# Compact projection of queries and keys, and row copies by DMA, in an attention and mixture-of-experts kernel

## The chip, the cores and the metric

The kernel runs on one core of a Trainium2 chip. The metric is the device time of one execution in microseconds (us). PE is TensorE, DVE is VectorE, ACT is ScalarE, POOL is GpSimd, and SP is the sync engine, which here only issues DMAs.

## What is computed

One layer on 64 sequences of 128 tokens of width 128, each with a context of 120 rows: cross-attention with 16 heads of 8 channels and a residual, then a mixture of 8 experts (two per token, hidden width 512) with a residual.

```python
q = (layernorm(x) @ Wq + bq)            # (64, 128, 128) -> 16 heads of 8
k = (ctx @ Wk + bk); v = (ctx @ Wv + bv)  # (64, 120, 128)
score = einsum('bhqd,bhkd->bhqk', q, k) / sqrt(8)
score = where(mask, -1e30, score)
x = x + einsum('bhqk,bhkd->bhqd', softmax(score), v) @ Wo + bo
probs = softmax(layernorm(x) @ Wr.T); two best experts of 8, weights not renormalised
x = x + sum over the two of weight * (gelu(layernorm(x) @ W1 + b1) @ W2 + b2)
```

## The kernel before

The work has an attention stage and an expert stage. The attention stage runs over 32 chunks of two sequences in slots: slot s holds the softmax part of chunk s, the first part of chunk s+1, the loads and transposes of chunks s+2 to s+4, and the tail and routing of chunks s-1 and s-2. Each engine has its own list of instructions, run in order; semaphores are the only link between them. The slots are written out at both ends and looped in between. The expert stage (39 tiles of 512 rows through W1 and W2, then the sum) starts when routing is done.

Scores are computed in full precision by splitting: a value is kept as a high and a low half in fp32r. The head dimension is 8, so a group of four heads (j = 0 to 3) shares the 128 partitions, 32 rows each: three times 8 rows with high or low halves, in an order that differs between queries and keys so that their products add up, and a few rows for the mask and the maximum. To get this layout, `project` (L1080) multiplies with weights that are already padded to it: four units u, two groups of heads each; two units for keys, two for queries, 8 matmuls of 256 columns each, 32 in a chunk (L1098 to L1104). For each unit `halve` (L953) on ACT writes the part that is to be subtracted into `part`, and `unsplit` (L591) on DVE subtracts it from PSUM, which gives the rows of `ks` or `qs` with high and low halves.

Scores are computed twice. `by_query` (L1132, 8 units per chunk) gives scores with queries on partitions; `best` (L603) on DVE takes their maxima `mx`. The maxima are transposed (L1254), negated and split into `negm` (L782, L784; the semaphore is `nm_split`). `by_key` (L1141, 8 units) gives the scores with keys on partitions and the negated maximum added through two rows of `qb`; ACT takes the exponential (`exponentials`, L964) and `weigh` (L1151) multiplies with the values. Both need a block operand with four heads apart: `kb` and `qb` are zero outside their diagonal blocks, and SP copies each head's 32 rows of `ks` and `qs` into its block: four DMAs for `kb` and four for `qb` (L338 to L347). After `nm_split`, two more DMAs put `negm` into rows 24 and 25 of `qb` (L353); `by_key` 0 of the next slot waits for them (`mrow`, L1145).

On PE a slot runs `project` 0 and 1 of chunk s+1, the head transposes of s-1, `by_key` 0 and 1, and then eight steps t with `weigh` t and `by_key` t+2; steps 0 and 1 add `project` 2 and 3, step 1 adds the values of s+1 and the transposes of s+2, steps 2 to 5 add two `by_query` each, step 7 the transpose of the maxima. On SP a slot issues the mask row (L327), the loads of x for s+4 (L283) and of the context for s+3 (L299), the `kb` and `qb` copies of s+1 and the two `negm` copies of s+1, in this order. `xcTh` and `xcTl`, the transposed input in halves, are made by POOL (L478, L480). In the expert stage `kb` and `qb[0]` hold weight tiles and hidden values.

## Time and profile before

| what | value |
|---|---|
| median of 3 runs | 1071.29 us (1067.43 to 1073.36) |
| profiled execution | 1068.33 us |
| its span in the profile | 1066.6 us |
| mean granted TensorE clock | 0.924 of full speed |
| busy: PE, DVE, ACT, POOL | 830.0, 777.7, 539.5, 485.5 us |
| DMA | 138.82 MB, mean 130 GB/s |

The profile gives the busy time of every engine, a timeline of instructions with what ended the idle time before each, groups of instructions by line, the issues of every DMA queue and a chain of work that ended last. The time of an execution is its span and a little more around it. Busy shares are averages over both stages, so a statement on one stage has to be read from that stage.

### The profile page before, as it was taken

Reading aid. Unit: us, or ns where it says so; the run is one execution under the profiler, and the core shown is the slowest. Engines: PE = TensorE matmul, PEld = TensorE weight load, DVE = VectorE, ACT = ScalarE, POOL = GpSimd, SP = SyncE. Lnnn points to the kernel's source line nnn. Section 1 sums busy time; section 2 is a strip of 40 time slices with the busy share of each in tenths; the row PEclk is TensorE's granted clock in tenths of the full one; section 3 lists DMA queues with packets and bytes.
Section 4 is the critical chain, followed back from the end, with each engine's and each line's share of the span. In section 5 each row is a group of like instructions: output and inputs, shape, how many; then the busy total and the mean of one; then the engine's idle time right before and its main releaser. Section 6 shows DMA issues by size and latency. Waiting matters only on the chain.

```text
span 1066.6 us, 23998 instructions
## 1 busy us (share of the span) xinstructions
PE 830.0 (78%) x5926; PEld 583.3 (55%) x5926; DVE 777.7 (73%) x2536; ACT 539.5 (51%) x1001; POOL 485.5 (46%) x705
## 2 busy tenths in 40 slices
PE   0587989898989989898998888148888888889700
PEld 0455666665656666565666654036666666666500
DVE  8865888888888888888888876626566656556535
ACT  1143555455555545455555443047677777777500
POOL 6222334343433435343343553704666666666620
PEclk9878999999999999999999986569999999999955
DMA  1234324233332423233232444466656666666359
GB/s 46 53 103 126 99 74 104 62 97 79 92 85 72 105 60 101 75 96 81 76 102 66 148 139 131 137 202 197 204 184 211 198 215 201 208 190 196 119 160 312
DMA packets 154719, 138.82 MB, mean 130 GB/s; under 512 B 25743, under 2 KB 122364, under 8 KB 153661
## 3 DMA queue, kind: packets, MB, share of 16 engines
q1 hardware_dynamic: 137148, 117.15, 38.9%
q0 software_dynamic: 9088, 17.07, 4.6%
q10 hardware_dynamic: 8448, 4.20, 1.3%
q8 instruction: 14, 0.23, 0.1%
q14 instruction: 21, 0.16, 0.0%
HBM read 72.61 MB, written 33.92 MB: 100 GB/s over the span
## 4 chain that ended last, share of the span: by engine, by line
PE 36%; DVE 22%; issue 15%; DMA 11%; SPq 7%; POOL 5%; ACT 3%; DVEq 1%; POOLq 1%; ACTq 0%
DVE mx L606 6%; DMA b2tile<-bsb 5%; PE bank L1148 5%; POOL yd L536 4%; PE bank L1158 4%; PE bank L1138 3%; DVE vyy L623 3%; PE bank L1098 3%; PE bank L1121 2%; PE bank L1100 2%; PE bank L1099 2%; DMA wsp<-yd 2%; DMA kb<-ks 2%; DVE rows L709 1%; PE bank L1262 1%
## 5 line engine op out<-in xcount | busy, mean ns | idle before, releaser
L536 POOL DMA_INDIRECT yd<-vs,idn x156 | 163.2, 1046 | 107.0 <-DVE vs L914 69.6
L504 POOL DMA_INDIRECT xd<-rows,posi x128 | 126.3, 987 | 159.1 <-DVE posi L685 123.5
L969 ACT ACTIVATE pt<-bank 120x512 f32<-120x512 f32 x256 | 145.6, 596 | 103.9 <-PE bank L1148 103.2
L894 DVE TENSOR_TENSOR qb<-hid,qb 128x512 fp32r<-128x512 f32 x156 | 108.2, 693 | 114.2 <-ACT hid L1054 114.0
L606 DVE TENSOR_REDUCE mx<-bank 128x4 f32<-128x480 f32 x256 | 161.0, 650 | 11.9 <-PE bank L1138 11.9
L1051 ACT ACTIVATE qb<-bank,b1tile 128x512 fp32r<-128x512 f32 x156 | 107.6, 690 | 77.2 <-PE bank L1313 71.1
L1138 PE MATMUL bank<-kb,qs 128*128 128x480 f32 x256 | 104.6, 454 | 46.1 <-DVE mx L606 33.7
L1148 PE MATMUL bank<-qb,ks 128*120 128x512 f32 x256 | 122.5, 499 | 5.7 <-DMA qb<-negm 5.5
L1158 PE MATMUL bank<-pt,vs 120*32 120x128 f32 x2048 | 113.5, 295 | 3.5 <-ACT pt L969 1.4
L1054 ACT ACTIVATE hid<-bank,b1tile 128x512 f32<-128x512 f32 x156 | 106.4, 682 | 0.0
L1138 PEld LDWEIGHTS bank<-kb,qs 128*128 128x128 f32 x256 | 48.7, 200 | 88.0 <-DVE mx L606 66.7
L1296 PE MATMUL bank<-qb,kb 128*128 128x512 f32 x156 | 71.5, 458 | 30.6 <-DMA b2tile<-bsb 25.3
L494 POOL TENSOR_SCALAR rows<-rows 128x256 f32<-128x256 f32 x32 | 13.1, 409 | 142.3 <-DVE rows L709 142.3
L962 ACT ACTIVATE part<-bank,rowselq 128x512 fp32r<-128x512 f32 x64 | 44.0, 687 | 60.9 <-PE bank L1104 60.9
L1148 PEld LDWEIGHTS bank<-qb,ks 128*120 128x120 f32 x256 | 45.1, 186 | 51.9 <-issue 33.9
L1158 PEld LDWEIGHTS bank<-pt,vs 120*32 120x32 f32 x2048 | 41.4, 111 | 51.8 <-issue 22.6
L601 DVE TENSOR_TENSOR qs<-bank,part 128x512 fp32r<-128x512 f32 x64 | 44.3, 691 | 33.9 <-ACT part L962 31.9
L962 ACT ACTIVATE part<-bank,rowselk 128x480 fp32r<-128x480 f32 x64 | 42.3, 662 | 46.7 <-PE bank L1102 45.7
L1311 PE MATMUL bank<-kb 128*128 128x512 f32 x156 | 63.0, 404 | 1.7 <-DMA b1tile<-bsb 1.6
L1313 PE MATMUL bank<-kb 128*128 128x512 f32 x156 | 62.3, 400 | 0.0
L1312 PE MATMUL bank<-kb 128*128 128x512 f32 x156 | 61.9, 397 | 0.0
L1299 PE MATMUL bank<-qb,kb 128*128 128x512 f32 x156 | 61.8, 396 | 0.0
(192 smaller groups left out, 2043.0 us busy)
## 6 DMA issues: line engine op xcount, KB each, us to landing
kb<-wd SPq DMA_DIRECT2D x78, 512.0 KB
qb<-qs SPq DMA_DIRECT2D x128, 128.0 KB, 2.4
kb<-ks SPq DMA_DIRECT2D x128, 120.0 KB
rows<-xd SPq DMA_DIRECT2D x39, 264.0 KB, 2.7
wd<-wsp SPq DMA_DIRECT2D x8, 1024.0 KB, 4.9
xres<-in_x SPq DMA_DIRECT2D x32, 128.0 KB, 2.2
hid<-in_L_ffn_W SPq DMA_DIRECT2D x16, 256.0 KB, 5.3
pt<-yd SPq DMA_DIRECT2D x16, 256.0 KB, 5.9
```

Source lines behind the costliest of these rows:

```text
L504: g.indirect_dma_start(xd, bass.IndirectOffsetOnAxis(ap=posi[r.parity][:, bk:bk + 1], axis=0), rows[r.parity][:, bk // 2, bk % 2, :], None ...
L536: g.indirect_dma_start(yd, bass.IndirectOffsetOnAxis(ap=idn[k][:, j:j + 1], axis=0), yrow[k][:, j, :], None, bounds_check=2 * NTOK - 1, oo ...
L606: v.tensor_reduce(mx[:, b, gg, :], wide[(4 + u) % 3][:, 0:J * KL].rearrange("p (j k) -> p j k", j=J), op=ALU.max, axis=AX.X).then_inc(w_fr ...
L894: v.tensor_tensor(hhl[:, 1, c, :], hid[:, c % 2, :], hhl[:, 0, c, :], ALU.subtract).then_inc(h_lo, 1)
L962: a.activation(dst, src, ACT.Identity, scale=rowsel[1 - u // 2][:, 0:1]).then_inc(w_part, 1)
L969: a.activation(pt[t % NP][:].rearrange("p j q -> p (j q)"), scores[t % 2][0:KL, :], ACT.Exp, scale=SCALE).then_inc(exp_done, 1)
L1051: a.activation(hhl[:, 0, c, :], bank[c][:, :], ACT.Gelu, bias=bias).then_inc(h_hi, 1)
L1054: a.activation(hid[:, c % 2, :], bank[c][:, :], ACT.Gelu, bias=bias).then_inc(h_val, 1)
L1138: t_.matmul(wide[(4 + u) % 3][:, 0:J * KL].rearrange("p (j k) -> p j k", j=J), qs[c.parity][:, b, g, :], kb[c.parity][:, g, :, b * KL:(b + ...
L1148: t_.matmul(scores[t % 2][0:KL, :].rearrange("p (j q) -> p j q", j=J), ks[s.parity][:, g, b * KL:(b + 1) * KL], qb[s.parity][:, b, g, :, : ...
L1158: last = t_.matmul(heads[R * j:R * j + R, g * S:(g + 1) * S], vs[s.parity][:, b, G * g + j, :], pt[t % NP][:, j, :], start=True, stop=True ...
L1296: t_.matmul(y[:, :], w[:, 0, 1, cs], hhl[:, 0, c, :], start=c == 0, stop=False)
```

## The change

`project` now runs once per chunk, two slots ahead (chunk s+2 in slot s, step 4), with the weights in their own order: 8 matmuls of 256 columns, queries into one half of a PSUM bank and keys into the other. `upper_qk` on ACT copies the bank as high halves into `comp`, `lower_qk` on DVE subtracts these from the bank, for the low halves. `comp` holds four parts of 128 rows by 256 columns. SP then copies rows from it: for each of three kinds of row and each of four groups, one DMA moves 32 rows of queries and keys into every fourth partition of `dense` (12 DMAs of 64 KB); a DMA from DRAM puts the mask into row 31 of each 32. Once these have landed, four DMAs of 256 KB copy `dense` into the diagonal blocks of `blk`, which holds queries and keys side by side. `by_query` and `by_key` read `dense` and `blk` instead of `qs`, `ks`, `qb`, `kb`. `negm` goes into rows 3 and 7 with four DMAs in place of two. The PSUM banks of `by_query` are handed round with the projection as a ninth unit (`unit_free`). The padded weights and biases, `part`, `qs`, `ks`, `qb`, `kb` and `augx` go; two memsets and four multiplications on DVE prepare `dense` once.

```diff
+    MSK, MHI, MLO = 31, 3, 7
+    KIND = 4
+    UNITS, PROJ = 9, 5
     NCH = B // 2
     HC = HID // P
...
-        ks = [sb(f"ks{k}", [P, G, K2], F32R) for k in range(2)]
-        qb = [sb(f"qb{k}", [P, 2, G, J, S], F32R) for k in range(2)]
-        kb = [sb(f"kb{k}", [P, G, J, K2], F32R) for k in range(2)]
+        comp = sb("comp", [P, 4, KW], F32R)
+        dense = [sb(f"dense{k}", [P, G, 2, KW], F32R) for k in range(2)]
+        blk = [sb(f"blk{k}", [P, G, J, 2, KW], F32R) for k in range(2)]
         vs_all = [sb(f"vs{k}", [P, 2, H, R]) for k in range(2)]
         vs = [v[0:KL] for v in vs_all]
...
-
-                    c = s + 2
-                    if n is None or n >= 0:
-                        sp.wait_ge(w_full, s.count(12, 4))
-                    if n is not None and n < 0:
-                        sp.wait_ge(prep, 1)
-                    sp.dma_start(augx[c.parity][2:3, 0:K2].bitcast(F32).rearrange("a (b k) -> a b k", b=2),
-                                 maskd.bitcast(F32)[bass.ds(c.count(2), 2), :].rearrange("(a b) k -> a b k", a=1)).then_inc(mask_row[c.parity], 16)
                 if exists(n, 4):
...
+                if exists(n, 2):
+
+                    c = s + 2
+                    k = c.parity
+                    if n is None or n >= 0:
+                        sp.wait_ge(b_full, s.count(8, 8))
+                    else:
+                        sp.wait_ge(drow_set, 4)
+                    sp.dma_start(dense[k][MSK:P:R, :, 1, 0:K2].bitcast(F32),
+                                 maskd.bitcast(F32)[bass.ds(c.count(2), 2), :].rearrange("(a c b) k -> a c (b k)", a=1, c=1)
+                                 .to_broadcast([J, G, K2])).then_inc(drow[k], 16)
+                    sp.wait_ge(comp_lo, c.count(1, 1))
+                    for part, src in enumerate((comp[:, 1:4:2, :], comp[:, 1:3, :], comp[:, 0:4:3, :])):
+                        for g in range(G):
+                            sp.dma_start(dense[k][part:P:KIND, g].bitcast(F32),
+                                         src[R * g:R * g + R].bitcast(F32)).then_inc(drow[k], 16)
+                    sp.wait_ge(drow[k], c.uses(16 * (1 + 3 * G)))
+                    if n is not None and n < 0:
+                        sp.wait_ge(pool_done, 2)
+                    for j in range(J):
+                        sp.dma_start(blk[k][R * j:R * j + R, :, j].bitcast(F32).rearrange("p g w n -> p g (w n)"),
+                                     dense[k][R * j:R * j + R].bitcast(F32).rearrange("p g w n -> p g (w n)")).then_inc(blks[k], 16)
                 if exists(n, 1):
                     c = s + 1
-                    for ready, dense, blocks, done in ((2, ks, kb, kblk), (4, qs, qb, qblk)):
-
-                        sp.wait_ge(w_free, c.count(12, ready))
-                        if n is not None and n < 1:
-                            sp.wait_ge(pool_done, 4)
-                        for j in range(J):
-                            src, dst = (x[c.parity][R * j:R * j + R] for x in (dense, blocks))
-                            if blocks is qb:
-                                src, dst = src.rearrange("p b g q -> p (b g) q"), dst.rearrange("p b g j q -> p (b g) j q")
-                            sp.dma_start(dst[:, :, j, :].bitcast(F32), src.bitcast(F32)).then_inc(done[c.parity], 16)
-
                     sp.wait_ge(nm_split, c.count(2, 2))
-                    sp.wait_ge(qblk[c.parity], c.uses(64))
-                    for half in range(2):
-                        row = MHI + half
-                        sp.dma_start(qb[c.parity][row:row + 1].rearrange("a b g j q -> a (b g j) q").bitcast(F32),
-                                     negm[c.parity][:, half, :].bitcast(F32)).then_inc(mrow[c.parity], 16)
+                    for half, row in enumerate((MHI, MLO)):
+                        for b in range(2):
+                            sp.dma_start(blk[c.parity][row:row + 1, :, :, 0, b * S:(b + 1) * S].bitcast(F32).rearrange("a g j q -> a (g j) q"),
+                                         negm[c.parity][b * G * J:(b + 1) * G * J, half, :].bitcast(F32)).then_inc(mrow[c.parity], 16)
...
-                def unsplit(u):
-
...
-                    v.tensor_tensor(*views, ALU.subtract).then_inc(w_free, 1)
+                def lower_qk():
+                    if not exists(n, 2):
+                        return
+
+                    f = s + 2
+                    dve.wait_ge(comp_hi, f.count(1, 1))
+                    v.tensor_tensor(comp[:, 0:4:2, :], wide[PROJ % 3][:, :].rearrange("p (w n) -> p w n", w=2),
+                                    comp[:, 1:4:2, :], ALU.subtract).then_inc(comp_lo, 1)
 
                 def best(u):
                     b, gg = divmod(u, G)
-                    dve.wait_ge(w_full, c.count(12, 5 + u))
-                    v.tensor_reduce(mx[:, b, gg, :], wide[(4 + u) % 3][:, 0:J * KL].rearrange("p (j k) -> p j k", j=J),
+                    i = u + (u >= PROJ)
+                    dve.wait_ge(w_full, c.count(UNITS, u + 2 + (u >= PROJ and exists(n, 2))))
+                    v.tensor_reduce(mx[:, b, gg, :], wide[i % 3][:, 0:J * KL].rearrange("p (j k) -> p j k", j=J),
                                     op=ALU.max, axis=AX.X).then_inc(w_free, 1)
 
...
                 for u in range(8):
+                    if u == PROJ:
+                        lower_qk()
...
+                put(v.memset(dense[k][:].bitcast(F32), 1.0))
...
+                v.tensor_scalar(dense[k][:, :, 0], dense[k][:, :, 0].bitcast(F32), rowsel[0][:, 0:1], MASKED, ALU.mult, ALU.mult).then_inc(drow_set, 1)
+                v.tensor_scalar(dense[k][:, :, 1], dense[k][:, :, 1].bitcast(F32), rowsel[1][:, 0:1], None, ALU.mult).then_inc(drow_set, 1)
...
-            def halve(c, u, n):
-
...
-                dst, src = (w[:, 0:2 * width].rearrange("p (g n) -> p g n", g=2)[:, :, 0:used] for w in (part[u % 2], wide[u % 3]))
-                a.activation(dst, src, ACT.Identity, scale=rowsel[1 - u // 2][:, 0:1]).then_inc(w_part, 1)
+            def upper_qk(s, n):
+                f = s + 2
+                if n == -2:
+                    act.wait_ge(w_full, 1)
+                else:
+                    act.wait_ge(w_full, (s + 1).count(UNITS, PROJ + 2))
+                    act.wait_ge(drow[1 - f.parity], (s + 1).uses(16 * (1 + 3 * G)))
+                a.activation(comp[:, 1:4:2, :], wide[PROJ % 3][:, :].rearrange("p (w n) -> p w n", w=2), ACT.Copy).then_inc(comp_hi, 1)
...
-                    if t in (1, 2) and exists(n, 1):
-                        halve(c, t + 1, n)
                     if t == 4 and exists(n, 0):
                         take_heads(s, 0, n)
+                    if t == 4 and exists(n, 2):
+                        upper_qk(s, n)
...
-            def project(c, u, n):
-
-                k = c.parity
-                halves, cols, am = (((wk3, slice(N2, N2 + KW), aug[1]), (wq3, slice(0, N2), aug[0]))[u // 2])
-                width = (KW, N2)[u // 2]
-                if n == -1 and u == 0:
+            def unit_free(s, i, n):
+
+                if i >= 3:
+                    if i - 3 != PROJ:
+                        pe.wait_ge(w_free, (s + 1).count(2 * G, i - 2 - (i - 3 > PROJ)))
+                    elif exists(n, 2):
+                        pe.wait_ge(comp_lo, s.count(1, 3))
+                    else:
+                        pe.wait_ge(w_free, (s + 1).count(2 * G, i - 5))
+                elif n != -1:
+                    pe.wait_ge(w_free, s.count(2 * G, i + 6))
+                elif i == PROJ % 3:
+                    pe.wait_ge(comp_lo, 1)
+
+            def project(s, n):
+
+                f = s + 2
+                k = f.parity
+                if n == -2:
                     pe.wait_ge(prep, 1)
...
-                    t_.matmul(dst, hi, xcTh[k][:, cols], start=True, stop=False)
-                    t_.matmul(dst, hi, xcTl[k][:, cols], start=False, stop=False)
-                    t_.matmul(dst, lo, xcTh[k][:, cols], start=False, stop=False)
-                    if u < 2:
-                        last = t_.matmul(dst, am[:, g].rearrange("p j r -> p (j r)"), augx[k][:, :], start=False, stop=True)
-                    else:
-                        last = t_.matmul(dst, am[:, g].rearrange("p j r -> p (j r)"), ones2[:, :], start=False, stop=True)
+                else:
+                    unit_free(s, PROJ, n)
+                pe.wait_ge(hl_done, f.count(1, 1))
+                for (hi, lo), cols, bias in ((wq2, slice(0, N2), aug[0]), (wk2, slice(N2, N2 + KW), aug[1])):
+                    dst = wide[PROJ % 3][:, cols]
+                    t_.matmul(dst, hi[:, :], xcTh[k][:, cols], start=True, stop=False)
+                    t_.matmul(dst, hi[:, :], xcTl[k][:, cols], start=False, stop=False)
+                    t_.matmul(dst, lo[:, :], xcTh[k][:, cols], start=False, stop=False)
+                    last = t_.matmul(dst, bias[:, :], ones2[:, :], start=False, stop=True)
                 last.then_inc(w_full, 1)
...
-            def by_query(c, u, n):
-
+            def by_query(s, u, n):
+
+                c = s + 1
                 b, g = divmod(u, G)
+                i = u + (u >= PROJ)
                 if u == 0:
-                    pe.wait_ge(kblk[c.parity], c.uses(64))
-                pe.wait_ge(w_free, c.count(12, 4 + max(u - 2, 0)))
-                t_.matmul(wide[(4 + u) % 3][:, 0:J * KL].rearrange("p (j k) -> p j k", j=J), qs[c.parity][:, b, g, :],
-                          kb[c.parity][:, g, :, b * KL:(b + 1) * KL], start=True, stop=True).then_inc(w_full, 1)
+                    pe.wait_ge(blks[c.parity], c.uses(64))
+                unit_free(s, i, n)
+                t_.matmul(wide[i % 3][:, 0:J * KL].rearrange("p (j k) -> p j k", j=J), dense[c.parity][:, g, 0, b * S:(b + 1) * S],
+                          blk[c.parity][:, g, :, 1, b * KL:(b + 1) * KL], start=True, stop=True).then_inc(w_full, 1)
 
             def by_key(s, t, n):
 
                 b, g = divmod(t, G)
                 if t == 0:
-                    pe.wait_ge(mrow[s.parity], s.uses(32))
+                    pe.wait_ge(mrow[s.parity], s.uses(64))
                 if n != 0 or t >= 2:
                     pe.wait_ge(exp_done, s.count(8, t - 1))
-                t_.matmul(scores[t % 2][0:KL, :].rearrange("p (j q) -> p j q", j=J), ks[s.parity][:, g, b * KL:(b + 1) * KL],
-                          qb[s.parity][:, b, g, :, :], start=True, stop=True).then_inc(b_full, 1)
+                t_.matmul(scores[t % 2][0:KL, :].rearrange("p (j q) -> p j q", j=J), dense[s.parity][:, g, 1, b * KL:(b + 1) * KL],
+                          blk[s.parity][:, g, :, 0, b * S:(b + 1) * S], start=True, stop=True).then_inc(b_full, 1)
...
-                if exists(n, 1):
-                    project(c, 0, n)
...
-                if exists(n, 1):
-                    project(c, 1, n)
...
-                    if exists(n, 1) and t in (0, 1):
-                        project(c, t + 2, n)
-                        if t == 1:
-                            values(c, n)
+                    if exists(n, 1) and t == 1:
+                        values(c, n)
...
-                    if exists(n, 1) and 2 <= t < 6:
-                        by_query(c, 2 * t - 4, n)
-                        by_query(c, 2 * t - 3, n)
+                    if exists(n, 1) and t >= 2:
+                        for u in ((0, 1), (2, 3), (4,), (5, 6), (7,), ())[t - 2]:
+                            by_query(s, u, n)
+                    if exists(n, 2) and t == 4:
+                        project(s, n)
...
```

## Rows read from the trace of the kernel before

**Rows 1.** The page, part 1: busy time, share of the span, instructions.

```profile
...
PE 830.0 (78%) x5926; PEld 583.3 (55%) x5926; DVE 777.7 (73%) x2536; ACT 539.5 (51%) x1001; POOL 485.5 (46%) x705
...
```

**Rows 2.** Timeline of PE, 249 to 268: start, length, engine, line, what, count.

```profile
...
251.10 0.72 PE L1148 MATMUL bank<-qb,ks 128*120 128x512 f32 x2
...
253.04 0.28 PE L1098 MATMUL bank<-xcTh,wqhi 128*128 128x256 f32 x1
253.15 0.28 PE L1099 MATMUL bank<-xcTl,wqhi 128*128 128x256 f32 x1
...
262.72 0.49 PE L1148 MATMUL bank<-qb,ks 128*120 128x512 f32 x1
...
265.95 0.28 PE L1254 MATMUL bank<-ident,mx 128*32 128x128 f32 x1 [0.30 <-DVE mx L606]
...
```

**Rows 3.** Timeline of all engines, 261 to 277.

```profile
...
266.58 0.28 DVE L784 SCALAR_TENSOR_TENSOR negm<-bank,negm 32x128 fp32r<-32x128 f32 x1
...
269.79 0.72 PE L1148 MATMUL bank<-qb,ks 128*120 128x512 f32 x2 [0.24 <-DMA qb<-negm]
...
276.99 1.28 POOL L480 TENSOR_TENSOR xcTl<-xcT,xcTh 128x512 fp32r<-128x512 f32 x1 [0.16 <-POOL xcTh L478]
...
```

**Rows 4.** Timeline of SP's issues, 229 to 330.

```profile
...
250.02 0.24 SPq L327 DMA_DIRECT2D augx<-maskd  x1
...
266.98 1.20 SPq L353 DMA_DIRECT2D qb<-negm  x2
...
270.83 2.65 SPq L347 DMA_DIRECT2D kb<-ks  x4
275.96 2.57 SPq L347 DMA_DIRECT2D qb<-qs  x4
285.46 1.20 SPq L353 DMA_DIRECT2D qb<-negm  x2
...
```

**Rows 5.** The chain that ended last, 260 to 330.

```profile
...
267.58 2.16 DMA qb<-negm
...
```

**Rows 6.** One line's issues, L347 from 200 to 500: min/median/max ns, and landing.

```profile
...
L347 SPq DMA_DIRECT2D kb<-ks x64: 593/616/664, 215.1 to 496.2; - x64
...
DMA to landing us min/median/max: 2.3/2.4/2.5
...
```

**Rows 7.** Groups by line and shape, 120 to 520: busy us, mean ns | idle before.

```profile
...
L601 DVE TENSOR_TENSOR qs<-bank,part 128x512 fp32r<-128x512 f32 x44 | 30.4, 691 | 18.2 <-ACT part L962 16.4 <-issue 1.8
L962 ACT ACTIVATE part<-bank,rowselq 128x512 fp32r<-128x512 f32 x44 | 30.2, 687 | 42.6 <-PE bank L1104 42.6
...
```

**Rows 8.** Half-microsecond windows, 83 to 98: busy us (x count) by engine, PEclk.

```profile
...
84.50:85.00 0.50, 0.00 (x0) 0.00 (x0) 0.47 (x2) 0.50 (x2) 0.43 (x1) 1.00 1.02 206
...
88.00:88.50 0.50, 0.00 (x0) 0.00 (x0) 0.00 (x0) 0.00 (x0) 0.50 (x1) 0.51 0.61 138
88.50:89.00 0.50, 0.11 (x1) 0.11 (x1) 0.00 (x0) 0.00 (x0) 0.50 (x1) 0.50 0.14 42
...
94.00:94.50 0.50, 0.50 (x4) 0.45 (x3) 0.00 (x0) 0.09 (x1) 0.00 (x0) 0.50 0.00 0
...
95.00:95.50 0.50, 0.50 (x10) 0.30 (x10) 0.39 (x2) 0.00 (x0) 0.00 (x0) 1.00 0.00 0
...
```

**Rows 9.** Timeline of PE, 33 to 56.

```profile
...
36.30 0.41 PE L1099 MATMUL bank<-xcTl,wkhi 128*128 128x256 f32 x1
36.52 0.41 PE L1100 MATMUL bank<-xcTh,wklo 128*128 128x256 f32 x1
...
55.68 0.78 PE L1148 MATMUL bank<-qb,ks 128*120 128x512 f32 x1
...
```

**Rows 10.** Timeline of SP's issues, 700 to 705, expert stage.

```profile
...
703.99 0.56 SPq L403 DMA_DIRECT2D b1tile<-bsb  x1
...
```

**Rows 11.** Timeline of SP's issues, 0 to 60.

```profile
...
52.89 1.20 SPq L353 DMA_DIRECT2D qb<-negm  x2
...
```

**Rows 12.** Timeline of SP's issues, 600 to 760.

```profile
...
626.24 1.20 SPq L353 DMA_DIRECT2D qb<-negm  x2
...
```

More of the change, by code:

```diff
@@ L101, in moe_attention @@
         onT = sb("onT", [P, S])
[L102 to L104 removed]
+        wq2 = [sb(f"wq{k}", [P, D], F32R) for k in ("hi", "lo")]
+        wk2 = [sb(f"wk{k}", [P, D], F32R) for k in ("hi", "lo")]
         wraw = sb("wraw", [P, 4, D])
[L106 to L110 removed]
+        brow = sb("brow", [2, 2, D])
+        augw = sb("augw", [2, D], F32R)
+        aug = [sb(f"aug{k}", [P, D], F32R) for k in "qk"]
         ones2 = sb("ones2", [P, N2], F32R)
@@ L179, in moe_attention @@
         flat = lambda t, spec: t[:].rearrange(f"{spec} -> p ({spec[2:]})")
-        kflat = [flat(kb[k], "p g j n") for k in range(2)]
+        kflat = [blk[k][:].rearrange("p g j w n -> p (g j w n)") for k in range(2)]
         wtile = [kflat[k][:, 0:4 * HID].rearrange("p (k w n) -> p k w n", k=2, w=2) for k in range(2)]
         xTh, xTl = ([kflat[k][:, 4 * HID + i * TB:4 * HID + (i + 1) * TB] for k in range(2)] for i in range(2))
-        hhl = flat(qb[0], "p b g j q").rearrange("p (k c t) -> p k c t", k=2, c=HC)
+        hhl = kflat[0][:, 4 * HID + 2 * TB:4 * HID + 2 * TB + 2 * HC * TB].rearrange("p (k c t) -> p k c t", k=2, c=HC)
         xrow = [rows[k][:].rearrange("p a b w -> p (a b) w") for k in range(2)]
@@ L209, in moe_attention @@
         tx_full, tx_taken, hi_done, hl_done, xbo_done = (sem(k) for k in ("tx_full", "tx_taken", "hi_done", "hl_done", "xbo_done"))
-        w_full, w_part, w_free = sem("w_full"), sem("w_part"), sem("w_free")
-        qblk, kblk, mrow = two("qblk"), two("kblk"), two("mrow")
+        w_full, w_free = sem("w_full"), sem("w_free")
+        comp_hi, comp_lo, drow_set = sem("comp_hi"), sem("comp_lo"), sem("drow_set")
+        drow, blks, mrow = two("drow"), two("blks"), two("mrow")
         v_full, v_taken = sem("v_full"), sem("v_taken")
@@ L715, in slot @@
                 route(0)
-                if exists(n, 1):
-                    unsplit(0)
-                    route(1)
-                    unsplit(1)
-                else:
-                    route(1)
+                route(1)
                 route(2)
@@ L750, in slot @@
                     last.then_inc(ln_chain, 1)
-                if exists(n, 1):
-                    unsplit(2)
                 if todo:
@@ L755, in slot @@
                     v.tensor_scalar(ve[:, :], mv[:, :, 1], EPS, None, ALU.add).then_inc(ln_chain, 1)
-                if exists(n, 1):
-                    unsplit(3)
                 newton(0)
@@ L814, in _ @@
             v.tensor_copy(maskf[:, :], masku[:, :]).then_inc(mask_f, 1)
-            for k in range(4):
-                put(v.memset(bst[k][:], 0.0))
             put(v.memset(ones2[:].bitcast(F32), 0.0))
             for k in range(2):
-                put(v.memset(augx[k][:].bitcast(F32), 0.0))
                 put(v.memset(aug[k][:].bitcast(F32), 0.0))
@@ L973, in slot @@
                 c = s + 1
-                if exists(n, 1):
-                    halve(c, 0, n)
-                    halve(c, 1, n)
                 if exists(n, -1):
@@ L1163, in slot @@
                 c = s + 1
-                if exists(n, 1):
-                    project(c, 0, n)
                 if exists(n, -1):
@@ L1171, in slot @@
                     turn_heads(s, -1)
-                if exists(n, 1):
-                    project(c, 1, n)
                 if exists(n, -1):
```

92 lines of the change are left out of this document (15 added, 77 removed).

## The prediction

> **What bounds the kernel now.** I read the page first: TensorE (PE) is busy 78% of the span [rows 1], an average over an attention stage (32 slots of one chunk each, up to about 650 us) and an expert stage that the change leaves alone. So I read one slot. The timeline shows a slot as a ring. `by_key` 0 starts on PE at 251.10; the last of the eight `by_key` matmuls starts at 262.72; the transpose of the maxima comes at 265.95 [rows 2]; DVE writes the second half of `negm` at 266.58 and that takes 0.28 us [rows 3]; SP then issues the two `negm` copies at 266.98 and 267.58, the second lands 2.16 us after its issue [rows 4, 5], and `by_key` 0 of the next slot starts at 269.79 with a wait marked as ended by that DMA [rows 3]. The ring takes 269.79 - 251.10 = 18.7 us. While the copies fly, PE is not idle: in its list the first two projections of the next chunk stand ahead of `by_key` 0 and fill the gap.
>
> The second thing to read is SP's own timeline, because SP executes its list in order [rows 4]. In a slot it issues 2 `negm`, 1 mask row, 2 loads, 4 `kb`, 4 `qb`: 13 issues between 266.98 and the next `negm` at 285.46, with long gaps between them. Four copies of L347 take 2.65 us to issue, the last one's own 0.62 us included [rows 4, 6]: one every (2.65 - 0.62) / 3 = 0.68 us, and (2.57 - 0.62) / 3 = 0.65 in the `qb` group; I use 0.66. Two `negm` issues take 1.20; taking 0.58 of it for the second, one comes every 0.62. Today nothing late is queued ahead of `negm`: the last `qb` issue ended 7 us earlier (275.96 + 2.57 = 278.5 against 285.46).
>
> **The change, part by part.**
>
> *Taken off the engines.* A chunk had 32 projection matmuls of 256 columns (L1098 to L1104), now 8. They start 0.117 us apart (253.04, 253.15 and so on [rows 2]), so PE loses 24 x 0.117 = 2.8 us a slot. ScalarE loses four `halve` passes and gains one copy of the same width, 4 x 0.68 - 0.69 = 2.0 us; DVE likewise four `unsplit` for one `lower_qk`, 2.0 us [rows 7] (two of each four are the narrower key halves, some 0.66 each). Matmuls of scores, values and heads, maxima and exponentials stay as they are. That saving counts only if engines set the slot.
>
> *Moved: the projection.* Chunk s+2 is now projected in slot s, at step t = 4 of 8, between `by_query` 4 and 5, and its halves are taken at once: `upper_qk` on ScalarE ahead of exponential 5, `lower_qk` on DVE ahead of `best(5)`. Its input must be split on POOL by then: before, `xcTl` ends at 276.99 + 1.28 = 278.27, 8.5 us into the slot [rows 3]; step 4 comes later, so I cost that wait at nothing (if the cover went, each us of lateness would add one to the slot).
>
> *Moved: SP's list.* In slot s, SP now first waits for `by_key` 7 of slot s (`b_full`), issues the mask copy, waits for `comp_lo` of chunk s+2, issues 12 row copies (64 KB each) into `dense`, waits until all have landed, issues 4 copies (256 KB) into `blk`, and only then reaches the wait for `nm_split` and the four `negm` copies of chunk s+1. So `negm` of s+1, which the first `by_key` of slot s+1 needs, is queued behind the whole row chain of chunk s+2, and that chain starts only late in slot s. Behind the stalled `by_key` 0, PE's whole list waits, and with it `project_out`, DVE's residual and the next `comp_lo`. The old slack of SP's list becomes part of the ring. Loads of `x` and `ctx` queue behind too, but they lead by a slot.
>
> The new ring, in two pieces:
>
> A, from `by_key` 0 to `b_full` (which I place with `comp_lo`). Before, 251.10 to 262.72 plus 0.4 for the matmul: 12.0. Off go the 16 projection matmuls that lay in it (1.9), on come the 8 new ones (0.9) and `upper_qk` (0.69), ahead of exponential 5: 11.7 at full clock. DVE cannot be much earlier: five maxima, the Newton steps, `normalise` and `norm_x1` stand ahead of `lower_qk` in its list.
>
> The clock then adds to A. PE will idle some 12 us in each ring (31 less the 18 of its own work, below). The trace shows what follows such idling: idle from 84.5 on, the granted clock went from 1.00 to 0.50 at 88.0, PE resumed at 88.9 and was busy, and the clock was back to 1.00 by 95.0: 5.6 us of work at 1.2 GHz instead of 2.4 [rows 8]. At 36 us, in another such stretch, projection matmuls start 0.22 us apart (36.30, 36.52 [rows 9]) instead of 0.117. 5.6 us at half speed do 2.8 us of work, so the loss is between 0 (hidden behind ScalarE and DVE) and 2.8. I take 2.6, since PE's timeline is nearly gapless in the first steps of a slot: A = 14.3.
>
> B, from there on SP. The mask copy: between 0.24 (the mask row's issue) and 0.62 (one `kb` issue) [rows 4, 6]; I take 0.4, between the two. Twelve row copies: no such copy exists today; the nearest rows are L347's (SBUF to SBUF, 32 partitions), 0.66 apart; the cheapest SBUF-to-SBUF issue is the small `b1tile` copy, 0.56 [rows 10], and a dearer one is bounded in rival 2. I take 0.66, the same kind of copy. The last is issued at 0.4 + 11 x 0.66 = 7.7 and lands 2.4 us later [rows 6]: 10.1. Four `blk` issues: 12.7 (twice the bytes of `qb`, same partitions). Four `negm` issues 0.62 apart: the last starts at 14.6 and lands 2.16 later: 16.8.
>
> So the ring is 14.3 + 16.8 = 31.1 us. Thirty slots (0 to 29) have both a row chain and a following `negm`. Before, `negm` of chunk 0 was issued at 52.89 and that of chunk 30 at 626.24 [rows 11, 12]: 573.4 us. Now 30 x 31.1 = 933: +360.
>
> *Start and end.* Other constants are made: the padded weights and biases go, two fills and four passes over `dense` come, all on DVE ahead of the first slots. I cost the difference at nothing; if it isn't, the first projection (36.30 [rows 9]) and all behind it move by as much, some us. But two row chains now lie bare before the first `by_key`. Chunk 0: projection at 36, 8 x 0.22 for its matmuls, 0.69 twice for the halves, so `comp_lo` at 39; rows and blocks of B landed at 39 + 10.1 + 2.6 = 52. Chunk 1: its projection after `by_query` 4, some 3 us on, then 1.8 + 1.4: `comp_lo` at 59, and B (16.4 without the mask copy) behind it: 75 against 55.68 [rows 9]. +19; between 12 (issues 0.56 apart) and 25 (B of rival 2). The last slots have no row chain and the expert stage is as before: 0.
>
> Sum: 1068.3 (the profiled execution; the median of the runs, 1071.3, is 3 more, within their spread) + 360 + 19 = **1447 us**.
>
> **One rule weighed.** The issue rows say 0.66 us each, on the path. The Trainium skill, page "DMA: Bandwidth & Descriptors", section "Issuing engines are not separate DMA queues", says that the time a sequencer takes to initiate a DMA is usually small relative to the DMA itself. By the rows the 21 issues of B take 0.4 + 16 x 0.66 + 4 x 0.62 = 13.4 us against 2.4 for a landing, so the trace speaks against it; with issues at next to nothing the time would be rival 3's.
>
> **Rivals.**
> 1. *The clock costs nothing* (PE's slow stretch hides behind ScalarE and DVE) or issues are a little cheaper. Ring 11.7 + 16.8 = 28.5: 855 - 573 + 17 = +299, **1367**. With issues at 0.56 as well B is 15.2 and the ring 26.9: 807 - 573 + 14, **1316**. For it: DVE's maxima limit the second half of the slot. Against: at 94.0 PE is still busy all of its half microsecond at half speed [rows 8].
> 2. *The queue is dearer:* 1.8 MB go in one burst; a 256 KB block copy lands late and `negm` behind it; issues 0.78 apart, landing 3 us; A = 16. B is 19.8 (0.6 + 11 x 0.78 + 3, 4 x 0.78, 3 x 0.66 + 2.5), the ring 35.8: 1074 - 573 + 25, **1590**. For it: no row shows so many copies in one go. Against: `qb` copies of 128 KB, four in a row, land in 2.4 us [rows 6].
> 3. *The other side, faster:* the row chain fits into the slack and engines set the slot. Then 2.8 off PE, 0.69 and two more `negm` issues (1.24) on: 17.8 instead of 18.7, 30 x -0.9 = -27, **1042**. It decides at 18.7 - 11.7 = 7 us for all of B: less two landings (2.4 and 2.16), 2.4 us for some 20 issues, 0.12 each. The cheapest issue in these rows is 0.24 [rows 4], so it needs a price that no row shows. With 0.24 to 0.4 each B is 9.1 to 12.2, the ring 20.8 to 23.9 and the time 1130 to 1225 (rival 4).
>
> **How the numbers follow.** Forecast (1400 to 1500) 0.52; rival 1 0.22; rival 2 0.18; rival 4 0.06; rival 3 0.02. Leaving out 2 in 10 at the outer ends, the range is 1300 to 1570. Within 0.5% is about what a measurement of this kernel can tell from no change; faster by more than that 0.02, within 0.01, slower 0.97.
>
> **What would show it.** Right: in the middle slots `by_key` 0 to `by_key` 0 is about 31 us, with PE waiting some 12 us for a DMA into `blk` from `negm`; SP's timeline shows mask, 12 row copies 0.66 apart, a gap of about 2 us, 4 block copies and 4 `negm` copies without a gap after `nm_split`; the granted clock falls to 0.5 in each slot. Wrong: `negm` issued soon after `nm_split`, row copies 0.1 to 0.3 apart, a slot near 18 us, or a wait on PE that ends with an engine's work instead of a DMA.

## The result, and the profile after

The changed kernel takes 1501.1 us (median of 10, 1497.7 to 1503.8) against 1071.35 (10 runs, 1066.93 to 1073.36) for the one before: 1.402 times as long, 95% interval 1.399 to 1.405. The forecast was 1447 in a range of 1300 to 1570. The profiled execution spans 1498.1 us, 431.5 more than before.

The page of the changed kernel, parts 1, 2, 4 and 5 (busy us, share and instructions of each engine; the granted clock in 40 slices, in tenths; the shares of the chain that ended last; one line's busy us and mean ns, then its engine's idle time before it and what ended that):

```profile
PE 810.4 (54%) x5158; PEld 544.7 (36%) x5158; DVE 703.0 (47%) x2423; ACT 481.2 (32%) x899; POOL 482.3 (32%) x703
...
PEclk9976677766667776667776667777657999999975
...
SPq 31%; PE 26%; DMA 15%; issue 11%; DVE 11%; POOL 3%; ACT 2%; POOLq 0%; ACTq 0%; DVEq 0%
...
L1111 PE MATMUL bank<-blk,dense 128*120 128x512 f32 x256 | 157.7, 641 | 393.1 <-DMA blk<-negm 393.1
```

TensorE runs 768 instructions fewer than in [rows 1] (24 in each of 32 chunks) but is busy for nearly as long, 810 us for 830: at the lower clock a matmul lasts longer, and the mean of `by_key` (128x512 as before) went from 499 to 641 ns. Nearly a third of the chain is SP issuing DMAs, and `by_key` (L1111) waited 393 us for the copies of `negm`; over 32 slots that is 12.3 us each, against 0.24 in the slot of [rows 3].

SP's issues in the changed kernel, around one slot (start, length of the group, line, what, count):

```profile
454.69 0.65 SPq L331 DMA_DIRECT2D dense<-maskd  x1
455.45 7.91 SPq L337 DMA_DIRECT2D dense<-comp  x12
464.88 3.46 SPq L343 DMA_DIRECT2D blk<-dense  x4
468.38 3.38 SPq L350 DMA_DIRECT2D blk<-negm  x4
```

Single issues of the last two groups, from the chain of that slot (start, length): the third and fourth block copy, then the first three of `negm`. The others take some 0.6 us.

```profile
466.22 0.67 SPq L343
...
466.93 1.40 SPq L343
...
468.38 1.05 SPq L350
...
469.48 1.02 SPq L350
...
470.54 0.59 SPq L350
```

The timeline of all its engines, same slot:

```profile
440.65 1.21 PE L1111 MATMUL bank<-blk,dense 128*120 128x512 f32 x2 [12.57 <-DMA blk<-negm]
...
454.53 0.68 DVE L588 TENSOR_TENSOR comp<-bank,comp 128x512 fp32r<-128x512 f32 x1
...
457.60 0.28 DVE L766 SCALAR_TENSOR_TENSOR negm<-bank,negm 32x128 fp32r<-32x128 f32 x1
...
473.14 1.20 PE L1111 MATMUL bank<-blk,dense 128*120 128x512 f32 x2 [12.52 <-DMA blk<-negm]
```

This is the new ring. `by_key` 0 starts at 440.65; SP's list starts 14.04 us later, with the mask copy at 454.69; the next `by_key` 0 starts 18.45 us after that. `negm` is written by 457.88 and lies there until SP comes to it at 468.38: 10.5 us in which nothing is wanted but SP's turn. In [rows 3, 4] the same step took 0.12 us (266.86 to 266.98).

The difference of 431.5 us by stretches, from the starts of `by_key` 0. Start: 55.68 to 78.45, +22.8. Slots 0 to 29: 573.35 before, 984.15 now (78.45 to 1062.60), +410.8. What follows slot 30's start: -2.1. Plain slots (2 to 27) take 32.4 us each, slots 0, 1, 28 and 29 take 35.6, 34.7, 35.9 and 34.5.

The granted clock, in windows of 1 us (busy us of PE, PEld, DVE, ACT, POOL; then PEclk, the DMA share and GB/s):

```profile
447.00:448.00 1.00, 1.00 (x6) 0.82 (x3) 0.00 (x0) 0.77 (x3) 0.58 (x1) 0.50 0.00 0
448.00:449.00 1.00, 1.00 (x15) 0.40 (x13) 0.70 (x2) 0.50 (x1) 0.84 (x2) 0.70 0.00 0
449.00:450.00 1.00, 1.00 (x15) 0.54 (x11) 1.00 (x5) 0.60 (x1) 0.48 (x1) 1.00 0.00 0
...
461.00:462.00 1.00, 0.00 (x0) 0.00 (x0) 0.00 (x0) 0.02 (x1) 0.69 (x2) 1.00 0.30 82
462.00:463.00 1.00, 0.00 (x0) 0.00 (x0) 0.00 (x0) 0.00 (x0) 0.78 (x1) 0.63 0.67 170
463.00:464.00 1.00, 0.00 (x0) 0.00 (x0) 0.00 (x0) 0.00 (x0) 0.92 (x1) 0.50 0.62 157
```

PE's last matmul before its wait ends at about 460.6; by 463 the clock is at 1.2 GHz. After PE resumed at 440.65 it worked at 1.2 GHz until about 448.6, 8.0 us; in the next slot, from 473.14 until about 479.3, 6.2 us. Both slots have the same time from `by_key` 0 to the mask copy, 14.04 and 14.05 us.

### The profile page after: what moved, and what is told of

It is laid out like the page before. It is cut to its first block, busy times and chain, and to the rows that moved or that the text cites. A ratio compares the mean times of both kernels' runs of the same rounds, so it can differ in the third digit from the quotient of the medians.

```text
span 1498.1 us, 22106 instructions
## 1 busy us (share of the span) xinstructions
PE 810.4 (54%) x5158; PEld 544.7 (36%) x5158; DVE 703.0 (47%) x2423; ACT 481.2 (32%) x899; POOL 482.3 (32%) x703
## 4 chain that ended last, share of the span: by engine, by line
SPq 31%; PE 26%; DMA 15%; issue 11%; DVE 11%; POOL 3%; ACT 2%; POOLq 0%; ACTq 0%; DVEq 0%
SPq L337 15%; PE bank L1111 8%; SPq L343 7%; SPq L350 6%; DMA dense<-comp 5%; PE bank L1121 5%; DMA blk<-negm 4%; DMA b2tile<-bsb 4%; POOL yd L532 3%; DVE mx L595 3%; PE bank L1075 2%; DMA wsp<-yd 2%; DVE vyy L612 1%; SPq L331 1%; PE bank L1062 1%
## 5 line engine op out<-in xcount | busy, mean ns | idle before, releaser
L1111 PE MATMUL bank<-blk,dense 128*120 128x512 f32 x256 | 157.7, 641 | 393.1 <-DMA blk<-negm 393.1
L1111 PEld LDWEIGHTS bank<-blk,dense 128*120 128x120 f32 x256 | 57.7, 241 | 454.5 <-DMA blk<-negm 247.4
L576 DVE TENSOR_TENSOR xres<-bank,xres 128x128 f32 (+1 forms) x64 | 18.3, 286 | 434.5 <-PE bank L1091 434.5
L861 DVE TENSOR_TENSOR blk<-hid,blk 128x512 fp32r<-128x512 f32 x156 | 108.2, 694 | 109.9 <-ACT hid L1011 109.5
L474 POOL TENSOR_SCALAR xcTh<-xcT 128x512 fp32r<-128x512 f32 x32 | 20.0, 624 | 426.1 <-ACT xcT L960 426.0
L1121 PE MATMUL bank<-pt,vs 120*32 120x128 f32 x2048 | 131.0, 336 | 23.2 <-ACT pt L929 23.1
L1008 ACT ACTIVATE blk<-bank,b1tile 128x512 fp32r<-128x512 f32 x156 | 107.6, 690 | 73.7 <-PE bank L1272 65.6
L1101 PE MATMUL bank<-blk,dense 128*128 128x480 f32 x256 | 96.5, 440 | 24.4 <-DMA blk<-dense 15.0
L1255 PE MATMUL bank<-blk 128*128 128x512 f32 x156 | 71.1, 456 | 28.0 <-DMA b2tile<-bsb 26.0
L1101 PEld LDWEIGHTS bank<-blk,dense 128*128 128x128 f32 x256 | 54.1, 212 | 44.6 <-DVE mx L595 16.4
L490 POOL TENSOR_SCALAR rows<-rows 128x256 f32<-128x256 f32 x32 | 13.1, 409 | 158.4 <-DVE rows L698 158.4
L1270 PE MATMUL bank<-blk 128*128 128x512 f32 x156 | 62.3, 400 | 1.8 <-DMA b1tile<-bsb 1.8
L1272 PE MATMUL bank<-blk 128*128 128x512 f32 x156 | 61.9, 397 | 0.0
L1271 PE MATMUL bank<-blk 128*128 128x512 f32 x156 | 61.5, 395 | 0.0
L1258 PE MATMUL bank<-blk 128*128 128x512 f32 x156 | 61.5, 394 | 0.0
L1256 PE MATMUL bank<-blk 128*128 128x512 f32 x156 | 61.3, 393 | 0.0
```

The costliest lines, as they stand in the source:

```text
L861: v.tensor_tensor(hhl[:, 1, c, :], hid[:, c % 2, :], hhl[:, 0, c, :], ALU.subtract).then_inc(h_lo, 1)
L1008: a.activation(hhl[:, 0, c, :], bank[c][:, :], ACT.Gelu, bias=bias).then_inc(h_hi, 1)
L1101: t_.matmul(wide[i % 3][:, 0:J * KL].rearrange("p (j k) -> p j k", j=J), dense[c.parity][:, g, 0, b * S:(b + 1) * S], blk[c.parity][:, g, ...
L1111: t_.matmul(scores[t % 2][0:KL, :].rearrange("p (j q) -> p j q", j=J), dense[s.parity][:, g, 1, b * KL:(b + 1) * KL], blk[s.parity][:, g, ...
L1121: last = t_.matmul(heads[R * j:R * j + R, g * S:(g + 1) * S], vs[s.parity][:, b, G * g + j, :], pt[t % NP][:, j, :], start=True, stop=True ...
```

## The experiments

The theory: `negm` waits for its turn in SP's list, so the time is set by the number of issues ahead of it, plus two landings (the time from an issue until its bytes have arrived) and the clock. Rivals: the bytes of the copies; the landing alone; the clock costing nothing; or twelve more issues being harmful wherever they stand. The times below are single profiled runs, each beside a run of the kernel before (1069.5 to 1074.2).

**`negm` from another queue.** The four copies go from SP's list to ScalarE's, ahead of `tope` (L973 of the changed kernel):

```diff
-                    sp.wait_ge(nm_split, c.count(2, 2))
-                    ... sp.dma_start(blk[...][row...], negm[...]) x4
+                    act.wait_ge(nm_split, c.count(2, 2))
+                    ... act.dma_start(blk[...][row...], negm[...]) x4
```

> The four negm copies are issued by ScalarE instead of SP, the row and block copies stay. Theory (negm is late only because it stands behind the row chain in SP's list): by_key 0 no longer waits for SP. The slot is then set by by_query 0, which needs the blocks: by_key 0 to comp_lo 14.0, mask 0.8, rows 9.4, three block issues 2.6 and a landing of 4.3, so 31 us after by_key 0, less the 5 to 7 us that by_query 0 comes after by_key 0 in its own slot: a ring of 24 to 26 instead of 32.8, about 1270 us (1230 to 1300). Rival (the bytes or the number of copies in a slot set the time, whatever waits for them): above 1450.

1297.8 us: 203 of the 430 come back. One slot of this run, all engines:

```profile
449.16 0.65 SPq L331 DMA_DIRECT2D dense<-maskd  x1
449.93 7.88 SPq L337 DMA_DIRECT2D dense<-comp  x12
...
452.06 0.28 DVE L759 SCALAR_TENSOR_TENSOR negm<-bank,negm 32x128 fp32r<-32x128 f32 x1
452.38 2.45 ACTq L968 DMA_DIRECT2D blk<-negm  x4
456.26 1.05 PE L1110 MATMUL bank<-blk,dense 128*120 128x512 f32 x2 [1.28 <-DMA blk<-negm]
459.35 3.44 SPq L343 DMA_DIRECT2D blk<-dense  x4
...
466.63 1.11 PE L1100 MATMUL bank<-blk,dense 128*128 128x480 f32 x2 [4.80 <-DMA blk<-dense]
474.26 0.62 SPq L331 DMA_DIRECT2D dense<-maskd  x1
```

`negm` is now issued 0.04 us after it is written, though SP is in the middle of its rows, and `by_key` 0 waits 1.28 us instead of 12.5. What is late next is the row chain itself: `by_query` 0 waits 4.8 us for the blocks, and the projection of the next chunk stands behind `by_query` 4 on PE, so mask to mask is 25.1 us here (25.1 to 27.2 in slots 2 to 27). What the 203 us bought is the place in the list: `negm` no longer waits for the row chain. The Trainium skill, page "DMA: Bandwidth & Descriptors", section "Issuing engines are not separate DMA queues", says that DMAs from any issuing engine run on the same 16 DMA engines, and that initiating on several saves only the sequencer's time to initiate, usually small relative to the DMA. The trace of the changed kernel disagrees with "small" here: the 21 issues of its slot took 15.4 us (0.65 + 7.91 + 3.46 + 3.38), while the last row landed 2.1 us after its issue began and the last `negm` 1.9 us.

**Fewer rows.** Only the first of three kinds of row is copied, four copies of twelve; the other rows of `dense` keep their old contents.

```diff
-                    for part, src in enumerate((comp[:, 1:4:2, :], comp[:, 1:3, :], comp[:, 0:4:3, :])):
+                    for part, src in enumerate((comp[:, 1:4:2, :],)):
```

> Of the 12 row copies the four of one kind are left (the rows of the other two kinds are left out). Theory (each issue lies on the path at 0.66 us): 8 x 0.66 = 5.3 us less in the ring, 27.5, and 30 x 5.3 = 159 plus some 10 at the start: about 1332 us (1310 to 1350). Rival (landing or something else covers the issues): above 1400.

1361.0 us, 11 above the upper end. SP's issues:

```profile
453.13 0.65 SPq L331 DMA_DIRECT2D dense<-maskd  x1
453.89 2.66 SPq L337 DMA_DIRECT2D dense<-comp  x4
458.04 3.44 SPq L343 DMA_DIRECT2D blk<-dense  x4
461.53 4.42 SPq L350 DMA_DIRECT2D blk<-negm  x4
```

Eight row issues fewer save 5.25 us, 0.66 each, as in the sum. But the four `negm` issues now take 4.42 us instead of 3.38 (the second of them alone 2.4 us), so a fifth of it is given back; why, no run shows.

**Thinner rows.** All twelve row copies, each with an eighth of its bytes (32 columns of 256), the rest of `dense` left as it was:

```diff
-                            sp.dma_start(dense[k][part:P:KIND, g].bitcast(F32),
-                                         src[R * g:R * g + R].bitcast(F32))
+                            sp.dma_start(dense[k][part:P:KIND, g, :, 0:R].bitcast(F32),
+                                         src[R * g:R * g + R, :, 0:R].bitcast(F32))
```

> All 12 row copies, each with 32 of its 256 columns (the rest of the rows is left out), so an eighth of the bytes. Theory (issue price, not bytes): the ring keeps its 12 issues at 0.66 and loses at most 0.5 us of landing: 1480 to 1501 us. Rival (bytes set it): 12 x 64 KB become 12 x 8 KB, some 5 us less a slot as in the run with four copies, 1340 to 1400 us.

1496.2 us, 5 less. The twelve issues take 7.87 us instead of 7.91. For the rows it is the count that costs, not the bytes.

**Thinner blocks.** Each of the four block copies takes 64 of 512 columns, the rest of `blk` left out:

```diff
-                        sp.dma_start(blk[k][...].rearrange("p g w n -> p g (w n)"), dense[k][...])
+                        sp.dma_start(blk[k][...].rearrange("p g w n -> p g (w n)")[:, :, 0:64], dense[k][...][:, :, 0:64])
```

> The four block copies carry 64 of 512 columns each (the rest is left out): the issues stay, the bytes fall to an eighth. Theory (the block copies' 1 MB fills the queue, and that is why block and negm issues came 0.85 apart instead of 0.66 and 0.62): issues fall back to 0.66 and 0.62, ring 32.8 - 0.9 - 0.8 = 31.1, about 1450 us (1435 to 1460). Rival (four copies from 16 partitions are dearer to issue as such): 1490 to 1501 us.

1444.0 us. SP's issues:

```profile
430.14 0.65 SPq L331 DMA_DIRECT2D dense<-maskd  x1
430.90 7.91 SPq L337 DMA_DIRECT2D dense<-comp  x12
440.32 2.59 SPq L343 DMA_DIRECT2D blk<-dense  x4
442.95 2.50 SPq L350 DMA_DIRECT2D blk<-negm  x4
```

With the block bytes gone, four block issues take 2.59 us (forecast 2.6) and four `negm` issues 2.50 (forecast 2.5); in the changed kernel they take 3.46 and 3.38. The next `by_key` 0 starts at 446.83, so B is 16.69 us, against a forecast of 16.8. The longer issues of the blocks and behind them are therefore caused by the 1 MB that the block copies move: with thin blocks all eight take 0.59 to 0.65 us each.

**The clock.** Fifty spare matmuls of 512 columns before `by_key` 0 in slots 2 to 29, while PE would wait:

```diff
                 if t == 0:
+                    if n is None or 2 <= n <= 29:
+                        for _ in range(50):
+                            t_.matmul(scores[0][:, :], wq2[0][:, :], xcTh[s.parity][:, :], start=True, stop=True)
                     pe.wait_ge(mrow[s.parity], s.uses(64))
```

> Before by_key 0 of slots 2 to 29, while PE waits for negm, PE runs 50 matmuls of 512 columns on old data into a bank that by_key 0 then overwrites; nothing else changes. Theory (the half clock after the wait adds 2 to 2.6 us to the first part of the ring): clock stays at 1.00, by_key 0 to the mask copy falls from 14.0 to about 11.7, 28 x 2.3 = 65 us less: about 1435 us. Rival 1 of the prediction (the clock costs nothing): 1495 to 1505 us.

1450.3 us, 51 less, although PE does more. PE's timeline, `by_key` 0 and the spare matmuls:

```profile
458.44 0.71 PE L1114 MATMUL bank<-blk,dense 128*120 128x512 f32 x2 [1.08 <-DMA blk<-negm]
...
475.83 11.70 PE L1110 MATMUL bank<-xcTh,wqhi 128*128 128x512 f32 x50
488.64 0.73 PE L1114 MATMUL bank<-blk,dense 128*120 128x512 f32 x2 [1.10 <-DMA blk<-negm]
```

The mask copy after this one starts at 500.28: A is 11.64 us at full clock (forecast 11.7), against 14.04 with the clock's fall (forecast 14.3). B is as before: its mask copy starts at 470.25, 18.39 us ahead of 488.64. So the clock costs 2.4 us of A in this slot, and 2.3 in the median of slots 2 to 27 (11.70 against 14.04). Of the whole slot it gave back less, 1.9 us on average (30.6 for 32.4), since B came out 0.4 longer on average (18.8 for 18.4); why, no run shows. So 51 us came back of the 65 that were expected.

**Twelve issues more in the kernel before.** Twelve copies of 16 KB into a spare tile that nothing reads, put into SP's list between the `qb` copies and its wait for `negm`:

```diff
+                        for part in range(3):
+                            for g in range(G):
+                                sp.dma_start(spare[part:P:4, g], zsrc[R * g:R * g + R]).then_inc(extra, 16)
                     sp.wait_ge(nm_split, c.count(2, 2))
```

> The kernel before with 12 copies more per slot on SP, SBUF to SBUF, 32 partitions into every fourth, 16 KB each, of data that nobody reads, put between the qb copies and the wait for nm_split; nobody waits for their landing but the same copies a slot later. Theory (issues cost only where the ring runs through them): SP has 7.0 us of slack there, 12 x 0.66 = 7.9 are needed, so about 1 us a slot, 1100 us (1070 to 1120). Rival (such copies cost 0.66 each wherever they stand): 30 x 7.9 = 237 more, about 1310 us.

1095.8 us, 22 more than the run beside it (1074.2). SP's issues:

```profile
424.30 2.57 SPq L350 DMA_DIRECT2D qb<-qs  x4
426.98 7.57 SPq L357 DMA_DIRECT2D spare<-zrows  x12
434.76 1.22 SPq L362 DMA_DIRECT2D qb<-negm  x2
```

7.6 us of issuing, at nearly the price of the rows, cost some 0.8 us a slot, because the list had 7 us of slack there. Whether the price of an issue is paid depends on what the chain waits for.

**No copies at all.** Row and block copies left out, so scores come from old contents:

```diff
-                            sp.dma_start(dense[k][part:P:KIND, g]..., src[R * g:R * g + R]...) x12
-                        sp.dma_start(blk[k][R * j:R * j + R, :, j]..., dense[k][R * j:R * j + R]...) x4
```

> The 12 row copies and the 4 block copies are left out (scores are computed from the constants in dense and blk); the compact projection, its two halving passes, the mask copy and the four negm copies stay. Theory (the engines' saving is hardly worth anything in this slot, because the negm copies are now bare and twice as many): by_key 0 to nm_split 15, four issues and a landing 4.1, so a ring of 19 to 19.5 against 18.7 to 19.1 before: about 1075 us (1055 to 1095). Rival (the engines' saving of 2.8 us of PE and 2.0 us of DVE a slot is what the change is worth once the copies are free): 1000 to 1040 us.

1120.2 us: missed, by 25 above the upper end. Most slots alternate between 19.8 and 21.1 us; those of the kernel before take 18.6 ((586.10 - 103.05) / 26). PE's timeline:

```profile
404.29 0.66 PE L1075 MATMUL bank<-ident,ots 128*128 128x128 f32 x4
406.57 0.45 PE L1080 MATMUL bank<-ident,on 128*128 128x128 f32 x1 [1.62 <-DVE on L559]
408.02 1.21 PE L1106 MATMUL bank<-blk,dense 128*120 128x512 f32 x2 [1.00 <-DMA blk<-negm]
```

And its clock, in 1 us windows:

```profile
405.00:406.00 1.00, 0.00 (x0) 0.00 (x0) 1.00 (x9) 0.22 (x1) 0.00 (x0) 0.80 0.04 8
406.00:407.00 1.00, 0.43 (x1) 0.18 (x1) 0.86 (x7) 0.00 (x0) 0.20 (x1) 0.50 0.08 17
...
415.00:416.00 1.00, 1.00 (x8) 0.51 (x6) 0.34 (x1) 0.63 (x2) 0.84 (x2) 0.58 0.00 0
```

Before, 16 of the 32 projection matmuls (the first two projections) stood around the transposes of the heads, ahead of `by_key` 0. Now PE idles there, first for DVE's quotients (`on`), then for `negm`, and the clock falls, for some 10 us around this `by_key` 0, which starts a slot of 21.1 us, and for 3.4 us (388.5 to 391.9) around the one before, which starts a slot of 19.8. The expectation had left the clock out.

**No copies, PE kept busy.** To the last kernel, 8 spare matmuls ahead of the transpose of `on` and 7 ahead of `by_key` 0:

```diff
+                        for _ in range(8):
+                            t_.matmul(scores[0][:, :], wq2[0][:, :], xcTh[s.parity][:, :], start=True, stop=True)
                     turn_on(s, -1)
```

> As the kernel changed, but with no row copies and no block copies (as in the run without them, which took 1120 us and 20.5 us a slot), and with TensorE kept busy in the gap that the projections used to fill: 8 spare matmuls of 512 columns before the transposition that waits for VectorE's quotients, and 7 more before by_key 0, in slots 2 to 29. If what is left against the kernel before (48 us) is mostly the granted clock, which fell to half in part of the slots of that run after an idle stretch of TensorE: slots of some 19.4 us, 1088 us (1075 to 1100). Rival, that the clock costs nothing there and the four copies of the maxima's rows, which land with nothing beside them, set the slot: 1112 us or more.

1097.8 us, with most plain slots at 19.4 to 19.6 and the clock at 1.00 in those; it fell, for 3.4 us each time, only at the few of some 21 us. So at least 22 us of the surplus are the clock's. Another 28 (against 1069.5 in the run beside it) stay: these slots are still 0.9 longer than before. That is the spare matmuls: in both runs the last `negm` copy lands 1.8 us after its issue began, but here `by_key` 0 starts 0.9 us after the landing, behind the last spare matmul. Without that hold a slot would take 18.7 us by an estimate from the two runs, 14.9 from `by_key` 0 to the first `negm` issue (15.7 before) and 3.8 from there to `by_key` 0 (2.8 before, with two issues in place of four), against 18.6 before. So even with copies that cost nothing and the clock kept up, no gain of the change is in sight; no run has just that.

**The row chain earlier.** To the kernel with `negm` on ScalarE's queue, the projection moved to step 2, ahead of most of `by_query`:

```diff
-    UNITS, PROJ = 9, 5
+    UNITS, PROJ = 9, 2
-                        for u in ((0, 1), (2, 3), (4,), (5, 6), (7,), ())[t - 2]:
+                        for u in ((0,), (1,), (), (2, 3), (4, 5), (6, 7))[t - 2]:
```

> negm from ScalarE as in the first run, and the projection moved ahead in the order of units: after by_query 1 instead of after by_query 4, with by_query 2 to 7 one to two steps later, so that comp_lo and by_key 7 come earlier than the bulk of by_query. Theory: by_key 0 to the row chain about 9.5 to 10, rows 9.4, blocks 7.3 to by_query 0 of the next slot, which comes 4.5 to 5 after its by_key 0: ring 21.5 to 22.5, about 1175 us (1140 to 1200). Rival (the order of units doesn't matter, the SP string does): no gain on the first run, 1290 to 1300.

1386.5 us: missed, and 89 slower than the kernel that it started from. From its timeline:

```profile
427.00 0.65 SPq L331 DMA_DIRECT2D dense<-maskd  x1
...
433.93 1.17 PE L1100 MATMUL bank<-blk,dense 128*128 128x480 f32 x2
...
437.07 3.65 ACTq L968 DMA_DIRECT2D blk<-negm  x4
437.17 3.58 SPq L343 DMA_DIRECT2D blk<-dense  x4
443.51 1.21 PE L1110 MATMUL bank<-blk,dense 128*120 128x512 f32 x2 [3.39 <-DMA blk<-negm]
```

The mask copy came 13.1 us after `by_key` 0 (413.90 to 427.00), where 9.5 to 10 were expected; `by_query` 7 now comes last in the slot, `negm` is issued at 437.07 together with 1 MB of blocks, its issues take 3.65 us instead of 2.45, and `by_key` 0 follows 2.8 us after the last issue has ended, instead of 1.4 in the run without the move. I had moved one wait and made another. The granted clock was also low, 0.62 on average in this slot and 0.72 in the run, the lowest of the runs here. That `negm` lands late because of the blocks is read from this one timeline; what the blocks, the order of units and the clock each cost, no run separated.

**`negm` on ScalarE's queue, PE kept busy.** Spare matmuls in that kernel's three idle places (14, 7, and 40 of 256 columns before `by_query` 0):

```diff
+                        for _ in range(14):
+                            t_.matmul(scores[0][:, :], wq2[0][:, :], xcTh[s.parity][:, :], start=True, stop=True)
                     turn_on(s, -1)
```

> The copies of the maxima's rows issued from ScalarE's queue (the run that took 1298 us, 25.5 us a slot), with spare matmuls before the transposition that waits for VectorE's quotients (14), before by_key 0 (7) and before by_query 0 (40 of 256 columns) in slots 2 to 28, so that TensorE doesn't idle. In that run the granted clock was 0.50 for some 3 us before each by_key 0's neighbours and again for some 3 us after by_query 0, which stands on the ring with the row and block copies. At full clock 1.5 to 3 us of a slot go: 1240 us (1213 to 1262). Rival, that the copies alone set the ring of that kernel: 1280 to 1300 us.

1269.1 us, 7 above the upper end; plain slots 24.6. That is 29 us back, half of what was expected, and only a lower bound for the clock: `by_query` 0 starts 0.9 us (median) after the blocks have landed, held by the last of the 40 spare matmuls. By an estimate from this trace, that hold is worth up to 27 slots x 0.9 = 24 us. It is the best kernel with the change's copies in it, and 200 us slower than the kernel before.

## Why the prediction came out as it did

*The mechanism held.* `negm` behind the row chain in SP's list, PE idle some 12 us (12.5), rows 0.66 apart, no gap after `nm_split`, the clock at 1.2 GHz in each slot: all are in the rows and runs above, and moving `negm` alone took back 203 us.

*A: 14.3 forecast, 14.04 measured.* The part at full clock (11.7; 11.64) and the clock's part (2.6; 2.4) each came out in size, so rival 1's 28.5 falls. The clock's part came out with luck: PE worked at 1.2 GHz for 8.0 and 6.2 us of the two slots shown, not 5.6, which would be 4.0 and 3.1 us if nothing hid them. That A is the same in both slots says that part of the slow stretch is hidden, against the reason that the prediction gave for 2.6.

*B: 16.8 forecast, 18.45 measured; this is the step that was mis-sized.* Mask copy to the first row: 0.4 forecast, 0.76. Rows and their landing (455.45 to 464.88): 9.7 and 9.43. Four block issues: 2.6 and 3.50. `negm`, from the first issue to `by_key` 0: 4.1 and 4.76. So +0.36, -0.27, +0.90 and +0.66. The failed sentence is "four `blk` issues: 12.7 (twice the bytes of `qb`, same partitions)": I used L347's issue price for copies with twice its bytes, and for what is issued behind them. The thin blocks give the forecast price back, so the bytes of the block copies are the cause. The extra sits in three issues, the fourth block copy (1.40) and the first two of `negm` (1.05 and 1.02); the other five stay at some 0.6. Rival 2 had this direction and this cause, a block copy with `negm` behind it, but raised every issue, the rows most (0.78), and those stayed at 0.66. B of 18.45 lies a little nearer to its 19.8 than to 16.8, and the 1501.1 us lie just above the 1400 to 1500 that the forecast was given 0.52 for. (Rival 2's sum comes to 1594, not 1590.)

*The slots with more in them.* I multiplied one plain ring by 30. Before, slots 0, 1, 28 and 29 already took 22.4, 25.0, 21.4 and 21.5 us (by the starts of `by_key` 0); now they take 34.5 to 35.9. Over plain ones they add 10.9 us, which the sum left out. Together with the plain ring (32.4 for 31.1, 30 x 1.34 = 40) that is the 51 us by which the 933 were short.

*Start and end.* +22.8 for +19, within the 12 to 25; 0 forecast for the end, -2.1.

*Rival 3's price of engine work.* The saving of 2.8 us on PE was counted as 0.9 net of the slot (17.8 for 18.7). With no copies in the way the slot took 19.8 to 21.1, and by the estimate above 18.7 at full clock. The prediction had seen that two projections fill PE's gap while the copies of `negm` fly, and still took their time off the slot; the wait that they covered stays when they go.

## What to carry to other kernels

Before putting copies into an in-order DMA list, look at what is queued behind them and who waits for that: twelve issues cost 22 us in all where the list had slack, and where it had none, the twelve row issues put 7.9 us into the path of every slot. Count issues first, then bytes, but expect issues of large transfers, and those behind them, to take longer. And work taken off an engine is only a gain where that engine ends the wait; if the work was filling one, taking it out can let the clock fall.

## What was not expected of the hardware

Issues take longer while large copies are under way, and not all alike. Four `negm` issues took 2.45 us with no block copies beside them, on ScalarE's queue as on SP's in the run without copies, and 2.50 behind thin blocks, 0.52 to 0.63 each; behind 1 MB of blocks they took 3.38, with the time in the first two, and 4.42 where the rows ahead of the blocks were few, with the time in the second. Which of the eight issues waits, and for how long, no run explains. And in the run without copies the granted clock fell to 0.50 in every slot shown, although PE had no idle stretch longer than 1.7 us there: at 405.6 it had been idle since 404.95, after 14 us at full clock in which its longest idle stretch was 0.8 us, and the clock stayed down until 415.8, 7.8 us after `by_key` 0. The Trainium skill, page "TensorE: Matmul & The Clock Gate", section "What's actually happening", gives two levels of the clock, 1.2 and 2.4 GHz. The trace agrees: the windows here show 0.50 and 1.00, with other values only in the window of a change.
